# Block 0 of a graph and expert kernel: scaled z kept in float32 in memory, rounded in a second ScalarE operation, remainder in one VectorE operation

**Profiler page.** One profiled execution on the slowest core, in us unless ns is written; L12 is line 12 of the kernel. 1 busy time (PEld: TensorE's weight loads), 2 busy tenths in 40 slices (PEclk: granted clock), 3 DMA queues, 4 the chain that ended last, 5 costly groups with the idle time before them and its releaser, 6 DMA issues. The chain is left out here.

```text
span 976.2 us, 16253 instructions
## 1 busy us (share of the span) xinstructions
PE 950.0 (97%) x4922; PEld 786.4 (81%) x4923; DVE 808.7 (83%) x1423; ACT 714.1 (73%) x951; POOL 428.8 (44%) x446
## 2 busy tenths in 40 slices
PE   5999999999999999999999999999999999999995
PEld 4887787878787878787878787878787878999995
DVE  4898989897989898989898988898989898667663
ACT  3778787777777777777777777777777777554552
POOL 5992305252515151515151525252424235577754
PEclk9999999999999999999999999999999999999998
DMA  9997998999999989898989898989999997123320
GB/s 349 361 333 293 362 361 335 350 350 354 336 361 343 369 331 371 336 367 336 366 336 367 334 362 332 369 340 371 377 410 366 359 316 260 34 70 107 85 76 21
DMA packets 61703, 299.02 MB, mean 306 GB/s; under 512 B 9161, under 2 KB 19788, under 8 KB 28896
## 3 DMA queue, kind: packets, MB, share of 16 engines
q1 hardware_dynamic: 56880, 289.21, 79.2%
q0 software_dynamic: 4352, 8.53, 2.4%
q10 hardware_dynamic: 432, 0.79, 0.2%
HBM read 289.37 MB, written 9.65 MB: 306 GB/s over the span
## 5 line engine op out<-in xcount | busy, mean ns | idle before, releaser
L516 DVE TENSOR_TENSOR lo<-raw,hi 128x1024 fp32r<-128x1024 f32 x512 | 611.1, 1222 | 65.4 <-ACT hi L368 48.5
L368 ACT CAST hi<-raw 128x1024 fp32r<-128x1024 f32 x512 | 533.2, 1054 | 154.4 <-PE ps L988 136.6
L986 PE MATMUL ps<-hi,zh 128*128 128x512 f32 x1024 | 408.2, 399 | 7.9 <-DVE zl L544 5.3
L988 PE MATMUL ps<-hi,zl 128*128 128x512 f32 x1024 | 400.3, 391 | 0.0
L987 PE MATMUL ps<-lo,zh 128*128 128x512 f32 x1024 | 399.2, 390 | 0.0
L986 PEld LDWEIGHTS ps<-hi,zh 128*128 128x128 f32 x1024 | 192.6, 188 | 63.3 <-DVE lo L516 15.5
L988 PEld LDWEIGHTS ps<-hi,zl 128*128 128x128 f32 x1024 | 192.5, 188 | 41.8
L987 PEld LDWEIGHTS ps<-lo,zh 128*128 128x128 f32 x1024 | 192.9, 188 | 37.9
L909 POOL TENSOR_TENSOR ms<-st 128x4 f32<-128x4 f32 x32 | 41.2, 1288 | 315.1 <-DVE st L523 315.1
L934 POOL DMA_INDIRECT buckets<-rows,slot x64 | 70.2, 1098 | 165.2 <-DVE slot L663 139.1
L925 POOL TENSOR_TENSOR ex<-cst,df 128x32 f32<-128x32 f32 x16 | 99.7, 6230 | 11.1 <-DVE df L630 11.1
(11 more groups left out here) (107 smaller groups left out, 712.7 us busy)
## 6 DMA issues: line engine op xcount, KB each, us to landing
raw<-in_adj SPq DMA_DIRECT2D x256, 1024.0 KB, 5.7
xg<-in_x SPq DMA_DIRECT2D x32, 256.0 KB, 5.3
u<-buckets SPq DMA_DIRECT2D x72, 66.0 KB
hid<-in_xt SPq DMA_DIRECT2D x13, 256.0 KB, 4.7
u<-in_wd SPq DMA_DIRECT2D x4, 512.0 KB, 7.7
out<-o,ids POOLq DMA_INDIRECT x72, 2.3
buckets<-rows,slot POOLq DMA_INDIRECT x64
hid<-in_xt ACTq DMA_DIRECT2D x3, 256.0 KB, 4.5
```

Of the source, the lines that this page charges most:

```text
L368: act.copy(hi[:, j % HL, :], raw[:, c % RAW, h, :]).then_inc(hi_done, 1)
L516: nc.vector.tensor_tensor(lo[:, j % HL, :], raw[:, c % RAW, h, :], hi[:, j % HL, :].bitcast(F32), ALU.subtract).then_inc(lo_done, 1)
L986: nc.tensor.matmul(dst, ah, bh, start=start, stop=False)
L988: return nc.tensor.matmul(dst, al, bh, start=False, stop=stop)
```

**Timings so far.**

- time, median of 3: 978.38 us (977.83 to 979.58)
- the profiled execution: 978.44 us, span 976.2 us
- TensorE busy: 950.0 us, 97%
- VectorE busy: 808.7 us, 83%
- ScalarE busy: 714.1 us, 73%
- memory traffic: 306 GB/s over the span

**Reference program.**

```python
x = x + _L0_gnn_ref(_layernorm(x), adj, weight, bias)   # relu([ln(x), adj @ ln(x)] @ weight + bias)
x = x + _L0_ffn_ref(_layernorm(x), W1, b1, Wg, bg, Wd, bd)  # gelu, softmax gate, best of 8 experts
```

**Modification.** In block 0, z_hi no longer writes the rounded z from PSUM. Its four activations write the scaled z in float32 into one of two 512-column tiles in SBUF (turned and pre, which are used otherwise only from block 1 on), ScalarE waits for its own writes, and one copy of 512 columns rounds the tile to zh. z_lo subtracts zh from that tile in one operation of 512 columns, in place of four of 128 columns that read PSUM. u_copy no longer waits for z_lo; from group 2 on, z_hi waits until z_lo has read the tile two groups earlier.

```diff
+        scaled = (turned, pre)
...
             def z_hi(g):
                 act.wait_ge(zu_done, g + 1)
                 act.wait_ge(rs_done, g + 1)
+                if g >= 2:
+                    act.wait_ge(zl_done, g - 1)
                 for t in range(BT):
                     z = (t % 2) * 2 * D + D
-                    last = act.activation(zh[:, g * BN + t * D:g * BN + (t + 1) * D], ps[:, ZB[g % 2] + t // 2, z:z + D],
+                    last = act.activation(scaled[g % 2][:, t * D:(t + 1) * D], ps[:, ZB[g % 2] + t // 2, z:z + D],
                                           ACT.Identity, scale=rsall[:, g * BT + t:g * BT + t + 1])
-                last.then_inc(zh_done, 1)
+                last.then_inc(zs_done, 1)
+                act.wait_ge(zs_done, g + 1)
+                act.copy(zh[:, g * BN:(g + 1) * BN], scaled[g % 2][:]).then_inc(zh_done, 1)
 
             def u_copy(g):
 
-                act.wait_ge(zl_done, g + 1)
...
             def z_lo(g):
 
                 dve.wait_ge(zh_done, g + 1)
-                for t in range(BT):
-                    sl = slice(g * BN + t * D, g * BN + (t + 1) * D)
-                    z = (t % 2) * 2 * D + D
-                    last = nc.vector.scalar_tensor_tensor(out=zl[:, sl], in0=ps[:, ZB[g % 2] + t // 2, z:z + D],
-                                                          scalar=rsall[:, g * BT + t:g * BT + t + 1],
-                                                          in1=zh[:, sl].bitcast(F32), op0=ALU.mult, op1=ALU.subtract)
-                last.then_inc(zl_done, 1)
+                sl = slice(g * BN, (g + 1) * BN)
+                nc.vector.tensor_tensor(zl[:, sl], scaled[g % 2][:], zh[:, sl].bitcast(F32), ALU.subtract).then_inc(zl_done, 1)
```

More of the change, by code:

```diff
@@ L202, in bass_gnn_moe_kernel @@
         zu_done, zh_done, zl_done = sem("zu_done"), sem("zh_done"), sem("zl_done")
-        u_done = sem("u_done")
+        u_done, zs_done = sem("u_done"), sem("zs_done")
         agt_done, ag_turned, pre_done, x2_done = sem("agt_done"), sem("ag_turned"), sem("pre_done"), sem("x2_done")
```

**Forecast.** In block 0 a loop across TensorE, ScalarE and VectorE was taken as the bound, not TensorE alone or memory. Loop +0.9, end +0.5 and start -0.5 us sum to +0.9 us: 979.2 us from 978.38 us, range 977.3 to 981.2.

**Effect.** The kernel needs nearly the same time, 0.16% more.

The changed kernel took 980.36 us against 979.35 us before on the same chips (medians of 15 runs each): ratio 1.0016, 95% interval 1.0009 to 1.0022. By the ratio it is about 1.6 us slower (0.9 to 2.2 us); the two medians are 1.0 us apart and the two means 1.4 us. The ratio lies inside "within 0.2%", the interval reaches just past it, and it is clear of zero. The profiled execution has a span of 977.8 us against 976.2 us.

A forecast was written before the change was run, and what follows sets the result against it.

The forecast's parts named there:

- within 0.2%: Whole kernel: the forecast class of a time changed by no more than 0.2%, given chance 0.70.
- A loop sets the pace, not TensorE alone: Block 0: a loop across TensorE, ScalarE and VectorE sets the pace, one turn of 9.13 us serving two chunks.
- The rounding adds 0.62 us a turn: Block 0 loop: a rounding of 512 columns, estimated at 0.58 us plus 0.04 us for the wait, +0.62 us.
- The single remainder takes 0.64 us, so it saves 0.49 us: Block 0 loop, VectorE: one 512-column operation of about 0.64 us replaces four that took 1.13 us, -0.49 us.
- Net +0.13 us a turn, +0.9 us: Block 0 loop: rounding less remainder saving gives +0.13 us a turn, over some seven turns +0.9 us.
- The start gains 0.5 us: Start of block 0: TensorE waited for group 0's remainder, whose rounding was long done, -0.5 us.
- The end of block 0 adds 0.5 us, as no statistics fill the gap: End of block 0: adj's last cast starts 0.62 us later, VectorE about 0.5 us later, TensorE already waits, +0.5 us.
- The strongest way to be much slower: Block 0: ScalarE's 0.3 us wait fills its period, 14 chunks lose 0.2 us each, 981.5 us; class slower 0.22.
- The way to be faster: Block 0: the start gains 1 us and the loop loses nothing, 977.4 us; class faster by over 0.2% 0.08.

**Why the prediction was right.**

The forecast was 979.2 us from 978.38 us, so 0.8 us slower (the terms add up to 0.9 us), and "within 0.2%". The change measured 0.16% slower (ratio 1.0016, 1.0009 to 1.0022), about 1.6 us; the medians, 979.35 and 980.36 us, are 1.0 us apart. The direction, the range and the class held. Luck had a part in how close the number came: the sum left out one cause, GpSimd, as large as the whole forecast (0.84 us net in the traces), and had one term too small.

**The main cause, outright.** In block 0 a loop across TensorE, ScalarE and VectorE sets the pace: a group's products, ScalarE's scaling, VectorE's remainder, the next chunk. One turn of it serves two chunks of adj (512 by 512 each; behind each chunk of block 0 the products of one group of 512 tokens are made). The change puts a rounding of 512 columns (0.62 us) on it and takes only 0.41 us off the VectorE side. With the rounding put in and VectorE's four remainder operations left as they were, the turn went from 9.12 to 9.74 us and the kernel was 0.48% slower; with the single remainder operation joined to it the turn came down to 9.33 us. With the single remainder operation but without the rounding (it subtracted zh from itself, so that both operands lay in SBUF and the remainder of z was left out) the turn went to 8.98 us and the kernel was 0.18% faster. The second cause is GpSimd, which makes the roots that the scaling needs. The new remainder has two operands in SBUF, and GpSimd operations that start while it runs are held until it ends. The roots, ready 5.6 us and more ahead of their scaling from group 4 to 14 of the kernel before, had a lead of only some 2 us, then 0.80 us in group 13, and that of group 14 held the scaling up by 1.3 us.

**The balance at the start of the last chunk of block 0** (chunk 15), from the traces of the kernel before and of the changed one; what the late root added is taken against a run of the changed kernel whose remainder read its first operand from PSUM, in which no root was late. Steps run from the scaling of one group to that of another:

| step | us |
|---|---|
| to the scaling of group 2: 24.30 to 23.77 us | -0.53 |
| group 2 to group 13: 50.04 to 51.16 us | +1.12 |
| group 13 to 14 without the late root: 4.61 to 4.82 us | +0.21 |
| the late root of group 14: 4.82 to 6.09 us | +1.27 |
| group 14 to the last chunk: 8.08 to 8.22 us (8.65 us without the late root) | +0.14 |
| sum: 87.03 to 89.24 us | +2.21 |

The late root costs 1.27 us and gives 8.65 - 8.22 = 0.43 us back right behind, 0.84 us net. So the 2.21 us are -0.53 us at the start, +1.33 us in the loop, +0.57 us at the end and +0.84 us for the late root. Of the 2.21 us some 0.6 us do not show in the span (976.2 to 977.8 us); behind that chunk six traces agree within 0.6 us, so single spans are not good for more than that.

**Point by point.**

- *A loop sets the pace, not TensorE alone.* Right. Taking 0.4 us of VectorE's time out of it, with nothing else changed, shortened the turn by 0.14 us, down to 8.98 us, where TensorE ran with even chunks of 4.49 us.
- *The rounding adds 0.62 us a turn.* Right: 9.74 less 9.12 us with the rounding alone put in; the copy took 0.62 us, its wait 0.03 us, and the next operation starts about 0.1 us before its end.
- *The single remainder takes 0.64 us, so it saves 0.49 us.* Too much: it took 0.69 us, and by start times the saving was 0.44 us. By the Trainium skill, page "VectorE: DVE Perf Modes", section "The TRN2 errata", a float32 tensor_tensor add with 512 columns takes 691 ns; the trace agrees for this subtraction (692 ns, and the same with one operand in PSUM). The forecast halved the duration of 1024 columns and added 0.05 us. The trace has 0.69 us for 512 columns and 1.22 us for 1024, so some 0.16 us do not depend on the columns (an estimate from these two), and halving took away half of that part too.
- *Net +0.13 us a turn, +0.9 us.* This is the term that was mis-sized: +0.21 us a turn and +1.33 us from group 2 to group 14. Both parts were off by at most 0.05 us (0.66 us added and 0.44 us saved by start times, against 0.62 and 0.49 us), but they nearly cancel, and the difference was off by more than half of itself.
- *The start gains 0.5 us.* Right: from VectorE's statistics to the first matmul of chunk 0 it is 2.66 us, against 3.09 us, thus -0.43 us; the rest of the 0.53 us is data that landed 0.1 us sooner.
- *The end of block 0 adds 0.5 us, as no statistics fill the gap.* Right in itself: from group 14's scaling to the last chunk it was 8.65 us against 8.08 us, +0.57 us, in the run where no root was late. In the changed kernel the late root hid most of it.
- *What was left out: the engine off the path.* The forecast counted columns and waits of three engines and never asked where the operands lie. With an operand of VectorE moved from PSUM to SBUF, each chunk has 0.69 us more in which a GpSimd operation that starts is held. Its chain then runs later and falls at other places under the remainder of adj, which also has both operands in SBUF. Together that took the lead of the roots from 5.7 us to about 2 us; with the operand back in PSUM it was 5.8 to 6.2 us again. With GpSimd's chain of roots cut from nine operations to five, or with the operand back in PSUM, groups 2 to 14 took 55.96 us instead of 57.25 us. That the time of the whole kernel follows is likely, not shown: with the short chain the ratio was 1.0008 (0.9999 to 1.0016), which overlaps 1.0016 (1.0009 to 1.0022).
- *The strongest way to be much slower (ScalarE's period fills up, 981.5 us).* It did not come: ScalarE still idled 0.34 and 0.65 us ahead of its scalings, and its wait on its own results took 0.03 us, not 0.3 us.
- *The way to be faster (a start that gains 1 us, a loop that loses nothing, 977.4 us).* It did not come: the start gained 0.5 us and the loop lost 1.33 us.

Why a root was late in the changed kernel and not in the run with the single remainder but without the rounding, where the same kind of operation held GpSimd, is open. There the lead was smaller (1.05 to 1.19 us from group 4 to 13), but it stayed, and group 14's root was still ready 0.30 us before it was wanted; in the changed kernel the lead was 1.91 us in group 11 and then fell to 0.09 us in three groups. How GpSimd's operations fall between VectorE's probably decides; no run here varied that alone.

**What to carry to other kernels.**

Where several engines hand one item round in a loop, cost the turn, not each engine's load: an operation put on an engine that is idle 1 us in every 4.6 us still cost its full 0.62 us. Before an operand is moved from PSUM to SBUF, look at what GpSimd does under the operation, at who waits for it, and by how much it is ahead: a lead that shrinks from 5.7 to 2 us costs nothing yet, and is the warning. And when two terms nearly cancel, take each duration from an operation of the same width in the trace: the single 512-column VectorE subtraction of w1 in the trace before took 0.68 us, and the forecast used 0.64 us:

```profile
87.93 0.68 DVE L571 TENSOR_TENSOR w1l<-hid,w1h 128x512 fp32r<-128x512 f32 x1
```

**What the runs showed that was not expected.**

**The start scatters by about as much as the whole effect.** TensorE has been idle for 5.06 us when chunk 0 begins in the changed kernel (3.1 to 5.5 us in the six traces), and then works at the lower granted level (0.50, 1.2 GHz) until the clock rises to the full 2.4 GHz. When it rises differs from trace to trace; each trace is of another kernel, so what part the kernel has in it is not shown. TensorE by windows (us; busy time and count; granted clock; DMA share; GB/s), first the changed kernel:

```profile
18.00:22.00 4.00, 4.00 (x13) 0.67 1.02 389
22.00:26.00 4.00, 4.00 (x20) 1.00 1.02 372
```

and the changed kernel with GpSimd's chain of roots cut to five operations:

```profile
18.00:22.00 4.00, 3.93 (x9) 0.50 1.04 375
22.00:26.00 4.00, 4.00 (x15) 0.74 0.85 304
```

The later rise cost that run some 1.4 us: from the first matmul of chunk 0 to the scaling of group 2 it took 7.55 us (18.07 to 25.62), against 6.19 us in the changed kernel (17.58 to 23.77) and in the one before (18.11 to 24.30). The run with the rounding alone had it too, 7.21 us. A comparison of spans of single executions would book this on whatever was changed; intervals from group 2 on do not.

**The two halves of the change do not add.** VectorE's single operation alone shortens the turn by 0.14 us, since TensorE then has no slack left; on top of the rounding it shortens it by 0.41 us (9.74 to 9.33 us).
